# Projecting each unit of 128 rows directly instead of two units transposed, and a four-slot table of scatter indices

## The chip, the cores and the metric

The kernel runs on one core of a Trainium2 chip. The metric is the device time of one execution in microseconds (us); lower is better. The engines that matter are TensorE (PE in the profile; its weight loads are PEld), VectorE (DVE), ScalarE (ACT) and GpSimd (POOL). SyncE (SP) issues most of the DMAs, POOL the indirect ones. Each engine works through its own list in order, and semaphores tie the lists together. The program's output goes to memory in the last microseconds of the last stage.

## The reference

The input `x` has 64 sequences of 64 rows with 128 features, 4096 rows in all. Four layers follow one another, each added to `x` after a normalisation:

```
x = x + _L0_xattn_ref(_layernorm(x, axis=-1), ctx_2048, ...)
x = x + _L0_ffn_ref(_layernorm(x, axis=-1), ...)
x = x + _L1_xattn_ref(_layernorm(x, axis=-1), ctx_2048, ...)
x = x + _L1_ffn_ref(_layernorm(x, axis=-1), ...)
```

The change is in the third layer and in the fourth. The third is a cross attention with 16 heads of width 64 over 64 context rows and one null key and value:

```
out = jnp.einsum('bhij,bhjd->bhid', attn, v)
out = out.transpose(0, 2, 1, 3).reshape(b, -1, INNER)      # INNER = 1024
out = jnp.einsum('bnf,fd->bnd', out, Wout)                 # 1024 -> 128
mu = jnp.mean(out, axis=-1, keepdims=True)
var = jnp.var(out, axis=-1, keepdims=True)
out = (out - mu) * jax.lax.rsqrt(var + EPS) * ln_scale + ln_bias
```

The fourth sends every row through a shared network and through the two best of eight expert networks, weighted, and adds the results.

## The kernel before

There are four stages, `attention0`, `experts`, `attention1` and `sorted_experts`, one after another on every engine. A barrier stands between them.

In `attention1` a **unit** is 128 rows (two sequences), and there are 32. A **tick** is one turn of a loop over n that every engine runs; in tick n each engine takes up a different step of several units, so that a unit passes through the engines over about ten ticks. The order inside a tick is written out by hand at the end of each engine's block (lines 1344 to 1360 for ScalarE, 1491 to 1505 for TensorE, 1632 to 1650 for VectorE). Every matrix of 32-bit numbers is split into an upper part (`_hi`) and a rest (`_lo`), and one product is three products, hi·hi, hi·lo and lo·hi, by the helper `three` (lines 1368 to 1371). Each is a matmul with a weight load of its own.

TensorE makes, in each tick, the attention output of one unit (`values`, L1461, two halves), the scores of another (`scores`, L1433), queries and keys (`queries`, `keys`, 256 columns wide), values (`values_in`, 512 wide) and transposes. ScalarE copies the attention output out of the accumulators as `oT_hi` (`out_upper`, L1323), VectorE makes `oT_lo` from it (`out_lower`, L1579).

The output projection is made for a **pair** of units in every second tick (`project`, L1465): the stationary operand is a 128x128 block of `Wout`, the moving one is `oT` of both units, 256 columns, eight blocks, 24 matmuls. The result is transposed (features in the partitions). ScalarE copies it out and adds the null value's part, which is one number for each partition (`out_turned`, L1334). TensorE turns it back with two transposes (`turn_out`, L1488), and VectorE copies it to `y_sb` and takes the statistics (`read_y`, L1593, and `stats_y`, L1600 to L1606). The accumulator region `yT_ps` / `y_ps` lies in one bank with half of the attention output `o_ps`, so `values` waits for its readers.

The null value's part is made once, by the same 24 matmuls with `nv` as the moving operand, 128 columns.

In `sorted_experts` the rows are sorted by expert and worked in **jobs** of 512 rows: 8 groups for the shared network, then 23 **tiles** of sorted rows. A job has four steps c = 0 to 3. For a tile t VectorE copies ids and weights out of the gathered rows (`tail`, L2230), makes the row numbers for the scatter (`back`, L2233), and, three jobs later than t's tail, multiplies the result by the weights into `y_out` (L2224), which has two slots. GpSimd then issues four indirect DMAs for the tile (L1916), which read the indices in `back` and the rows in `y_out` and write to memory (`planes`); they count up the semaphore `added[t % 2]`. Before it writes `y_out` of tile t, VectorE waits for the DMAs of tile t-2. `back` has a slot for every tile.

The lines of VectorE's list that the change touches stand in this order in a job: the tail copy and `back` of tile t in step 2, `y_out` of tile t-3 in step 3.

## Time and profile before

| | us |
|---|---|
| median of 3 runs (lowest, highest) | 1528.49 (1523.43, 1531.16) |
| the profiled execution: time, span | 1531.16, 1529.3 |
| busy in the span: PE, PEld, DVE, ACT, POOL | 1274.5, 1052.8, 1012.4, 889.1, 619.6 |
| mean granted TensorE clock | 0.924 |

The span runs from the first to the last instruction. A busy TensorE is not one at its peak, since matmuls overlap: what a matmul costs in a stream is the distance from its start to the start of the next. In the page's strip of 40 slices (38.2 us each) the steady part of `attention1` is slices 21 to 29. There TensorE is busy nine tenths or more at full clock, VectorE and ScalarE five to seven tenths. In the steady part of the tiles, slices 36 to 38, TensorE is at nine tenths and the other three at six or seven. Between them lie slices in which the granted clock is at five to eight tenths.

### The profile page before, as it was taken

To read this page: it belongs to the slowest core of one execution; us is meant where nothing else is said; L and a number is where in the kernel's file an instruction comes from. 1 tells how busy PE (TensorE), PEld (TensorE's weight loads), DVE (VectorE), ACT (ScalarE), POOL (GpSimd) and SP (SyncE) were. 2 spreads that over 40 slices of the span, in tenths; PEclk is the share of its full clock that TensorE was granted. 3 is DMA by queue.
4 is the path that set the end of the run, shared out by engine and by line. 5 is a ranking of instruction groups with operands and counts; after the bars stand their busy time and mean duration, and the time that the engine had idled before them with its cause. 6 is when DMAs were issued, how large, how long until landed. Compare 5 with 4: busy or idle time off the path is not lost. (4 is left out here: it accounts for less than half of the span.)

```text
span 1529.3 us, 36918 instructions
## 1 busy us (share of the span) xinstructions
PE 1274.5 (83%) x13441; PEld 1052.8 (69%) x13441; DVE 1012.4 (66%) x2018; ACT 889.1 (58%) x1661; POOL 619.6 (41%) x680
## 2 busy tenths in 40 slices
PE   4888888299999999994899999999962767799980
PEld 3777776178777787783798888988851555577760
DVE  5888887566777668763356676666754765476662
ACT  3777777466566666653455666556632455577750
POOL 3222221145555555563223232332220665067771
PEclk9999999599999999997899999999985587799995
DMA  4222221332221322122100000000001221136746
GB/s 139 91 86 87 88 87 56 112 90 77 83 63 49 90 77 70 49 76 79 46 9 16 9 17 9 16 9 9 2 2 48 85 68 36 44 103 216 217 152 175
DMA packets 90357, 108.59 MB, mean 71 GB/s; under 512 B 15594, under 2 KB 57194, under 8 KB 90218
## 3 DMA queue, kind: packets, MB, share of 16 engines
q1 hardware_dynamic: 80906, 80.73, 17.7%
q0 software_dynamic: 9312, 26.03, 4.9%
q8 instruction: 84, 1.38, 0.4%
q14 instruction: 55, 0.45, 0.1%
HBM read 61.11 MB, written 29.82 MB: 59 GB/s over the span
## 5 line engine op out<-in xcount | busy, mean ns | idle before, releaser
L813 POOL TENSOR_TENSOR b_h_lo<-b_h,b_h_hi 128x512 fp32r<-128x512 f32 x168 | 216.5, 1293 | 179.9 <-ACT b_h_hi L837 179.4
L832 ACT ACTIVATE b_zg<-b_zg 128x512 f32<-128x512 f32 x168 | 97.6, 581 | 81.4 <-PE b_zg L876 81.2
L837 ACT ACTIVATE b_h_hi<-b_h 128x512 fp32r<-128x512 f32 x168 | 105.1, 626 | 67.0 <-DVE b_h L1041 66.8
L1041 DVE TENSOR_TENSOR b_h<-b_zg,b_uw 128x512 f32<-128x512 f32 x168 | 116.2, 691 | 32.0 <-ACT b_zg L832 26.7
L1916 POOL DMA_INDIRECT planes_dram<-d_y_out,d_back x92 | 96.3, 1046 | 80.9 <-DVE d_y_out L2224 58.9
L1034 DVE TENSOR_TENSOR b_uw<-b_zu,b_gw 128x512 f32<-128x512 f32 x128 | 88.2, 689 | 58.2 <-PE b_zu L876 51.0
L2193 DVE TENSOR_TENSOR d_h_lo<-d_h,d_h_hi 128x512 fp32r<-128x512 f32 x124 | 84.0, 696 | 37.5 <-ACT d_h_hi L1954 17.6
L1579 DVE TENSOR_TENSOR c_oT_lo<-c_oy,c_oT_hi 128x512 fp32r<-128x512 f32 x64 | 44.1, 689 | 94.1 <-ACT c_oT_hi L1323 94.1
L1240 POOL TENSOR_TENSOR c_prob<-c_prob,c_recip 128x512 f32<-128x512 f32 x64 | 65.4, 1043 | 99.3 <-DVE c_recip L1572 99.3
L314 POOL TENSOR_TENSOR a_qx<-a_qT,headmask 128x256 f32<-128x256 f32 x64 | 37.9, 613 | 147.0 <-ACT a_qT L349 147.0
L1229 POOL TENSOR_TENSOR c_c_hi<-c_craw,c_zero 128x256 fp32r<-128x256 f32 x32 | 19.7, 614 | 170.5 <-issue 164.2
L520 DVE TENSOR_REDUCE a_top<-a_score_ps 128x8 f32<-128x1024 f32 x64 | 78.0, 1219 | 16.1 <-PE a_score_ps L411 16.0
L1948 ACT ACTIVATE d_h<-d_z,d_b_tab 128x512 f32<-128x512 f32 x56 | 38.5, 688 | 83.7 <-PE d_z L1982 63.9
L1891 POOL DMA_INDIRECT rows_dram<-d_pay,d_dest x64 | 68.4, 1069 | 34.7 <-issue 18.4
L1369 PE MATMUL c_p<-c_c_hi,c_wk_hi 128*128 128x256 f32 x256 | 76.6, 299 | 5.0 <-ACT c_qx L1288 4.2
L524 DVE TENSOR_TENSOR a_prob<-a_score_ps,a_top 128x1024 f32<-128x1024 f32 x64 | 78.4, 1225 | 3.6
L420 PE MATMUL a_probT_ps<-identity,a_prob 128*128 128x128 f32 x512 | 69.3, 279 | 10.2 <-ACT a_prob L338 10.2
L1954 ACT ACTIVATE d_h_hi<-d_h 128x512 fp32r<-128x512 f32 x124 | 77.1, 623 | 0.0
L333 ACT ACTIVATE a_probT<-a_probT_ps 128x512 f32<-128x512 f32 x128 | 68.8, 589 | 11.6 <-PE a_probT_ps L420 11.6
L874 PE MATMUL b_zu<-b_x_hi,b_w_hi 128*128 128x512 f32 x168 | 67.6, 402 | 7.5 <-DVE b_uw L1034 7.5
L1370 PE MATMUL c_p<-c_c_lo,c_wk_hi 128*128 128x256 f32 x256 | 73.7, 288 | 0.0
L1371 PE MATMUL c_p<-c_c_hi,c_wk_lo 128*128 128x256 f32 x256 | 73.7, 288 | 0.0
(354 smaller groups left out, 4171.8 us busy)
## 6 DMA issues: line engine op xcount, KB each, us to landing
rows_dram<-a_blank SPq DMA_DIRECT2D x32, 520.0 KB
b_gw<-gates_dram SPq DMA_DIRECT2D x64, 256.0 KB, 3.8
d_up_slot<-d_up_tab POOLq DMA_DIRECT2D x15, 512.0 KB
d_down_slot<-d_down_tab POOLq DMA_DIRECT2D x15, 512.0 KB
d_xg<-rows_dram SPq DMA_DIRECT2D x23, 260.0 KB
b_gm<-gates_dram SPq DMA_DIRECT2D x32, 160.0 KB, 4.0
c_craw<-in_c_ctxT_dram SPq DMA_DIRECT2D x16, 256.0 KB, 2.9
d_pay<-planes_dram SPq DMA_DIRECT2D x16, 256.0 KB, 4.6
```

What stands on the lines that cost most here:

```text
L520: dve.tensor_reduce(by_band(top[:, b, :]), score_ps[:, :, b, :, :], AX.X, ALU.max).then_inc(max_done.sem, 1)
L524: dve.tensor_tensor(prob[:, b, :, :].rearrange("p (i t) k -> p i t k", t=2), score_ps[:, :, b, :, :], by_band(top[:, b, :]).unsqueeze(3).t ...
L813: pool.tensor_tensor(h_lo[:, m % HS, :], h[:, m % HF, :], h_hi[:, m % HS, :].bitcast(F32), ALU.subtract).then_inc(lo_done.sem, 1)
L832: act.activation(zg_ps[:, n % ZG, :], zg_ps[:, n % ZG, :], ACT.Silu).then_inc(sg_done.sem, 1)
L837: act.activation(h_hi[:, m % HS, :], h[:, m % HF, :], ACT.Copy).then_inc(hi_done.sem, 1)
L1034: dve.tensor_tensor(uw[:, n % 2, :], zu_ps[:, n % ZU, :], gate_tile(s), ALU.mult).then_inc(weighed.sem, 1)
L1041: dve.tensor_tensor(h[:, n % HF, :], zg_ps[:, n % ZG, :], uw[:, n % 2, :], ALU.mult).then_inc(h_done.sem, 1)
L1369: pe.matmul(dst, hi, m_hi, start=start, stop=False)
L1370: pe.matmul(dst, hi, m_lo, start=False, stop=False)
L1916: pool.indirect_dma_start(planes, bass.IndirectOffsetOnAxis(ap=back[:, t, u:u + 1], axis=0), y_out[:, t % 2, u, :], None).then_inc(added[t ...
L1954: act.activation(h_hi[:, q % HS, :], h[:, q % HF, :], ACT.Copy).then_inc(hi_done.sem, 1)
L2193: dve.tensor_tensor(h_lo[:, q % HS, :], h[:, q % HF, :], h_hi[:, q % HS, :].bitcast(F32), ALU.subtract).then_inc(lo_done.sem, 1)
```

## The change

Each unit is now projected by itself, in every tick. The operands change places: `oT` of the unit is the stationary one, a block of `Wout` the moving one, 128 columns, and the result has rows in the partitions, as `y_sb` wants it. So the transposes (`turn_out`), ScalarE's copy (`out_turned`) and `yT` fall away. The null value's part becomes a row of 128 numbers that is the same in every partition. VectorE copies it once to `y_null` and adds it as it reads each unit's result. `project` moves up in TensorE's tick, between the two halves of `queries`; `read_y` moves to the head of VectorE's tick, and statistics are taken for one unit at a time, with a one-element `memset` in place of a second piece of work between them. `roots` and `normalise_y` come one tick earlier. `oT_hi` and `oT_lo` keep two units in place of two pairs.

In `sorted_experts` the index table `back` shrinks from one slot for each of the 23 tiles to four, and a wait is added for tiles 4 and up: before the tail copy of tile t, VectorE waits for the scatters of tile t-4.

```diff
 # ScalarE
-            def out_turned(w):
...
-                    act.activation(yT[:, :], yT_ps, ACT.Identity, bias=y_null[:, 0:1]).then_inc(y_out.sem, 1)
 # TensorE
 def values(w, i):
                     if i == 0:
                         pe.wait_ge(lo_x.sem, lo_x.at(min(w + 6, UNITS)))
-                        pe.wait_ge(y_read.sem, y_read.at(max((w - 1) // 2, 0)))
                     else:
-                        pe.wait_ge(null_out, 1)
-                        pe.wait_ge(y_out.sem, y_out.at(w // 2))
+                        pe.wait_ge(y_read.sem, y_read.at(w))
 def project(w):
-                if is_unit(w) and w % 2 == 0:
...
-                    for r in range(PAIRS):
-                        m = three(yT_ps, wo_hi[:, r, :], wo_lo[:, r, :], cols(oT_hi, r), cols(oT_lo, r),
+                if is_unit(w):
+                    if w == 0:
...
+                        for r in range(PAIRS):
+                            m = three(y_ps[:, 1, :], nv_hi[:, :], nv_lo[:, :], wo_hi[:, r, :], wo_lo[:, r, :],
+                                      r == 0, r == PAIRS - 1)
+                        m.then_inc(null_made, 1)
+                        pe.wait_ge(null_out, 1)
+                    pe.wait_ge(lo_o.sem, lo_o.at(min(2 * (w + 1) + 1, LAST_Q)))
+                    pe.wait_ge(y_read.sem, y_read.at(w))
+                    rows = lambda t, r: t[:, w % 2, r, :, :].rearrange("p b q -> p (b q)")
                     for r in range(PAIRS):
+                        m = three(y_ps[:, w % 2, :], rows(oT_hi, r), rows(oT_lo, r), wo_hi[:, r, :], wo_lo[:, r, :],
                                   r == 0, r == PAIRS - 1)
                     m.then_inc(projected.sem, 1)
-            def turn_out(w):
...
-                        m = pe.transpose(y_ps[:, j, :], yT[:, j * P:(j + 1) * P], ident[:, :])
 # VectorE
 def read_y(w):
-                    dve.tensor_copy(y_sb[:, g % 2, j:j + 2, :], y_ps).then_inc(y_read.sem, 1)
...
+                    dve.tensor_tensor(y_sb[:, g % 2, j, :], y_ps[:, w % 2, :], y_null[:, :], ALU.add).then_inc(y_read.sem, 1)
+                    dve.wait_ge(y_read.sem, y_read.at(w + 1))
+                    link(dve.bn_stats(y_stats[:, w % 2, :], y_sb[:, g % 2, j, :]))
+                    dve.memset(scratch[:, :], 0.0)
+                    dve.bn_aggr(y_agg[:, g % 2, j, :], y_stats[:, w % 2, :]).then_inc(aggregated.sem, 1)
 # sorted_experts
-        back = sb("back", [P, TILES, GROUP], mybir.dt.int32)
+        back = sb("back", [P, 4, GROUP], mybir.dt.int32)
 # VectorE
                     t = k + 1 - FIRST
+                    if t >= 4:
+                        dve.wait_ge(added[t % 2], 16 * GROUP * ((t - 4) // 2 + 1))
                     dve.wait_ge(xg_in[t % 2], 16 * (t // 2 + 1))
                     link(dve.tensor_copy(tail[:, t % 4, :, :], xg[:, t % 2, :, 0:2]), t_step)
```

TensorE, before, where an even tick turns from the queries to the keys. A row names line, operation, out<-moving or stationary inputs, and columns; `c_oy` is the accumulator of the projection, and what an instruction waits for stands in brackets. Of the 24 matmuls of the block the first three and the last stand here.

```order
L1369 MATMUL c_p<-c_x_hi,c_wq_hi 128x256 [waits c_v_out,c_lo_x]
...
L1371 MATMUL c_p<-c_x_hi,c_wq_lo 128x256
L1369 MATMUL c_oy<-c_oT_hi,c_wo_hi 128x256 [waits c_y_read,c_lo_o]
L1370 MATMUL c_oy<-c_oT_lo,c_wo_hi 128x256
L1371 MATMUL c_oy<-c_oT_hi,c_wo_lo 128x256
...
L1369 MATMUL c_p<-c_c_hi,c_wk_hi 128x256 [waits c_q_out,c_lo_c]
```

TensorE, changed, the same place, now in every tick, even or odd.

```order
L1355 MATMUL c_p<-c_x_hi,c_wq_hi 128x256 [waits c_v_out,c_lo_x]
...
L1357 MATMUL c_p<-c_x_hi,c_wq_lo 128x256
L1355 MATMUL c_oy<-c_wo_hi,c_oT_hi 128x128 [waits c_y_read,c_lo_o]
L1356 MATMUL c_oy<-c_wo_lo,c_oT_hi 128x128
L1357 MATMUL c_oy<-c_wo_hi,c_oT_lo 128x128
...
L1355 MATMUL c_p<-c_x_hi,c_wq_hi 128x256 [waits c_v_out,c_lo_x]
...
L1355 MATMUL c_p<-c_c_hi,c_wk_hi 128x256 [waits c_q_out,c_lo_c]
```

The block has as many matmuls as before, is half as wide and comes twice as often. It now has six matmuls of the queries before it and six behind.

VectorE, changed, from the end of one tick of `attention1` into the next.

```order
L1554 TENSOR_TENSOR c_oT_lo<-c_oy,c_oT_hi 128x2x4x64 [waits c_hi_o]
L1513 TENSOR_REDUCE c_top<-c_s 128x2x8 [waits c_scored]
L1572 TENSOR_TENSOR c_y_sb<-c_oy,c_y_null 128x128 [waits c_resid,c_projected]
L1574 BN_STATS c_y_stats<-c_y_sb 128x6 [waits c_y_read]
L1575 MEMSET c_scratch 128x1 [waits c_y_step]
L1576 BN_AGGR c_y_agg<-c_y_stats 128x2
L1520 TENSOR_SCALAR c_top<-c_top 128x16 [waits c_p0,c_topped]
L1527 TENSOR_TENSOR c_prob<-c_s,c_top 128x2x8x64 [waits c_turned1,c_turned0,c_clipped]
```

Before, the four rows from L1572 to L1576 were not there: the clip of `top` followed the reduction directly.

VectorE, changed, one job of the tiles. Semaphores of this stage show the name of an earlier stage's that had the same number; `b_sw_w_pool` and `b_sw_w_hi` are `added[0]` and `added[1]` here.

```order
L2196 TENSOR_TENSOR d_y_out<-d_f,d_tail 128x512 [waits a_probT,b_sw_w_pool,a_turned]
L2165 TENSOR_TENSOR d_h_lo<-d_h,d_h_hi 128x512 [waits a_recip,a_oT_ps] x3
L2069 SCALAR_TENSOR_TENSOR d_x_lo<-d_t,d_norm_w,d_x_hi 128x512 [waits d_xhi]
L2204 COPY d_tail<-d_xg 128x8 [waits a_xnT_ps_done,b_sw_w_pool]
L2205 SCALAR_TENSOR_TENSOR d_pad<-d_tail,d_dummy 128x4 [waits a_sub]
L2207 SCALAR_TENSOR_TENSOR d_back<-d_pad,d_tail 128x4 [waits a_sub]
L2159 TENSOR_SCALAR d_h<-d_z,d_b_tab 128x512 [waits a_o,a_resid]
L2165 TENSOR_TENSOR d_h_lo<-d_h,d_h_hi 128x512 [waits a_recip,a_oT_ps]
L2196 TENSOR_TENSOR d_y_out<-d_f,d_tail 128x512 [waits a_probT,b_sw_w_hi,a_turned]
```

The order is the old one; the tail copy waits for one semaphore more.

## Rows read from the trace of the kernel before

**Rows 1.** Windows: us, busy us by engine, TensorE clock, DMA

```profile
800.00:1100.00 300.00, 298.46 (x4812) 267.11 (x4814) 201.37 (x394) 179.92 (x323) 93.25 (x106) 1.00 0.04 11
1345.00:1475.00 130.00, 119.93 (x572) 92.84 (x570) 89.32 (x177) 94.66 (x162) 93.06 (x101) 1.00 0.61 189
```

**Rows 2.** Timeline (start us, us): TensorE's wide block and its successor

```profile
941.11 0.28 PE L1369 MATMUL c_oy<-c_oT_hi,c_wo_hi 128*128 128x256 f32 x1
...
943.95 0.28 PE L1369 MATMUL c_p<-c_c_hi,c_wk_hi 128*128 128x256 f32 x1
```

**Rows 3.** Timeline: TensorE's product of the null value and its successor

```profile
769.49 0.22 PE L1369 MATMUL c_oy<-c_nv_hi,c_wo_hi 128*128 128x128 f32 x1
...
772.11 0.33 PE L1369 MATMUL c_p<-c_c_hi,c_wk_hi 128*128 128x256 f32 x1
```

**Rows 4.** Timeline: TensorE with and without the transposes of y

```profile
949.79 0.60 PE L1442 MATMUL c_t<-identity,c_prob 128*128 128x128 f32 x4
...
950.37 0.48 PE L1369 MATMUL c_p<-c_wv_hi,c_c_hi 128*128 128x512 f32 x1
...
960.88 0.60 PE L1442 MATMUL c_t<-identity,c_prob 128*128 128x128 f32 x4
961.23 0.48 PE L1369 MATMUL c_p<-c_wv_hi,c_c_hi 128*128 128x512 f32 x1
```

**Rows 5.** Timeline: TensorE in an odd tick, queries then keys

```profile
953.49 0.39 PE L1369 MATMUL c_p<-c_x_hi,c_wq_hi 128*128 128x256 f32 x1
...
954.91 0.28 PE L1371 MATMUL c_p<-c_x_hi,c_wq_lo 128*128 128x256 f32 x1
955.26 0.35 PE L1369 MATMUL c_p<-c_c_hi,c_wk_hi 128*128 128x256 f32 x1
```

**Rows 6.** Timeline: VectorE's subtraction and ScalarE's exponential in that tick

```profile
955.63 1.23 DVE L1552 TENSOR_TENSOR c_prob<-c_s,c_top 128x1024 f32<-128x1024 f32 x1
...
958.10 1.05 ACT L1309 ACTIVATE c_prob<-c_prob 128x1024 f32<-128x1024 f32 x1
```

**Rows 7.** Timeline: VectorE in two tiles of the sorted experts

```profile
1403.80 0.69 DVE L2224 TENSOR_TENSOR d_y_out<-d_f,d_tail 128x512 f32<-128x512 f32 x1
...
1409.11 0.16 DVE L2230 COPY d_tail<-d_xg 128x8 f32<-128x8 f32 x1
...
1410.85 0.68 DVE L2224 TENSOR_TENSOR d_y_out<-d_f,d_tail 128x512 f32<-128x512 f32 x1
```

**Rows 8.** Timeline: GpSimd's first and last scatter of two tiles

```profile
1404.76 1.21 POOL L1916 DMA_INDIRECT planes_dram<-d_y_out,d_back  x1 [1.38 <-DVE d_y_out L2224]
...
1409.15 0.96 POOL L1916 DMA_INDIRECT planes_dram<-d_y_out,d_back  x1 [0.30 <-issue]
...
1411.82 1.21 POOL L1916 DMA_INDIRECT planes_dram<-d_y_out,d_back  x1 [0.56 <-DVE d_y_out L2224]
...
1415.88 0.96 POOL L1916 DMA_INDIRECT planes_dram<-d_y_out,d_back  x1 [0.31 <-issue]
```

**Rows 9.** Timeline near the end: last scatter, and who waits for it

```profile
1486.85 0.96 POOL L1916 DMA_INDIRECT planes_dram<-d_y_out,d_back  x1 [0.30 <-issue]
...
1489.15 0.69 DVE L2224 TENSOR_TENSOR d_y_out<-d_f,d_tail 128x512 f32<-128x512 f32 x1 [4.35 <-DMA planes_dram<-d_y_out,d_back]
```

**Rows 10.** Timeline: tile 0's last scatter, tail copies of tiles 4 and 22

```profile
1342.79 0.95 POOL L1916 DMA_INDIRECT planes_dram<-d_y_out,d_back  x1 [0.30 <-issue]
1343.39 0.32 DVE L2230 COPY d_tail<-d_xg 128x8 f32<-128x8 f32 x1
...
1474.81 0.40 DVE L2230 COPY d_tail<-d_xg 128x8 f32<-128x8 f32 x1
```

**Rows 11.** Windows and timeline: two neighbouring stretches and TensorE's idle time

```profile
1223.90:1230.70 6.80, 4.50 (x24) 3.43 (x23) 4.71 (x12) 3.56 (x7) 5.28 (x6) 1.00 0.31 87
1230.70:1237.50 6.80, 6.03 (x20) 5.27 (x21) 4.26 (x14) 4.97 (x8) 1.58 (x2) 0.50 0.19 58
...
1231.47 0.35 PE L1995 MATMUL d_r<-d_rw,d_x_hi 128*128 128x16 f32 x1 [3.07 <-DVE d_x_lo L2097]
```

More of the change, by code:

```diff
@@ L1125, in attention1 @@
         probT = sb("probT", [P, 2, PAIRS, P])
-        oT_hi, oT_lo = split("oT", [P, 2, PAIRS, 2, 2, N])
+        oT_hi, oT_lo = split("oT", [P, 2, PAIRS, 2, N])
         y_sb = sb("y_sb", [P, 2, GROUP, C])
@@ L1264, in _ @@
         def _(act):
-            for m in (normed, hi_x, q_out, k_out, p0_done, exp_done, probT_out, hi_o, y_out, root_done):
+            for m in (normed, hi_x, q_out, k_out, p0_done, exp_done, probT_out, hi_o, root_done):
                 m.credit(act)
@@ L1346, in _ @@
                 queries_out(n + 1, 0)
-                roots(n - 4)
+                roots(n - 3)
                 queries_out(n + 1, 1)
-                out_turned(n - 3)
                 keys_out(n + 1, 0)
@@ L1364, in _ @@
         def _(pe):
-            for m in (turned_x, q_made, k_made, v_made, scored, *turned, valued, projected, y_turned):
+            for m in (turned_x, q_made, k_made, v_made, scored, *turned, valued, projected):
                 m.credit(pe)
@@ L1465, in project @@
             def project(w):
-                if w == -2:
-                    weights.wait(pe, len(jobs))
-                    pe.wait_ge(lo_o.sem, lo_o.at(1))
-                    for r in range(PAIRS):
-                        m = three(yT_ps[:, 0:P], wo_hi[:, r, :], wo_lo[:, r, :], nv_hi[:, :], nv_lo[:, :],
-                                  r == 0, r == PAIRS - 1)
-                    m.then_inc(null_made, 1)
-                if is_unit(w) and w % 2 == 0:
-                    p = w // 2
-                    pe.wait_ge(lo_o.sem, lo_o.at(min(2 * (w + 2) + 1, LAST_Q)))
-                    pe.wait_ge(y_read.sem, y_read.at(p))
-                    cols = lambda t, r: t[:, p % 2, r, :, :, :].rearrange("p w b q -> p (w b q)")
-                    for r in range(PAIRS):
-                        m = three(yT_ps, wo_hi[:, r, :], wo_lo[:, r, :], cols(oT_hi, r), cols(oT_lo, r),
+                if is_unit(w):
+                    if w == 0:
+                        weights.wait(pe, len(jobs))
+                        pe.wait_ge(lo_o.sem, lo_o.at(3))
+                        for r in range(PAIRS):
[6 more added lines that the diff above has]
+                    rows = lambda t, r: t[:, w % 2, r, :, :].rearrange("p b q -> p (b q)")
+                    for r in range(PAIRS):
+                        m = three(y_ps[:, w % 2, :], rows(oT_hi, r), rows(oT_lo, r), wo_hi[:, r, :], wo_lo[:, r, :],
                                   r == 0, r == PAIRS - 1)
                     m.then_inc(projected.sem, 1)
-            def turn_out(w):
-                if is_unit(w) and w % 2 == 0:
-                    pe.wait_ge(y_out.sem, y_out.at(w // 2 + 1))
-                    pe.wait_ge(lo_o.sem, lo_o.at(min(2 * (w + 2) + 2, LAST_Q)))
-                    for j in range(2):
-                        m = pe.transpose(y_ps[:, j, :], yT[:, j * P:(j + 1) * P], ident[:, :])
-                    m.then_inc(y_turned.sem, 1)
             for n in ticks:
@@ L1632, in _ @@
             for n in ticks:
+                read_y(n - 3)
                 clip(n)
@@ L1642, in _ @@
                 values_out(n, 0)
-                read_y(n - 4)
-                stats_y(n - 4)
                 next_stats(n - 7)
@@ L2232, in step @@
                                                   op0=ALU.is_equal, op1=ALU.mult), t_step)
-                    dve.scalar_tensor_tensor(out=back[:, t, :], in0=pad[:, :], scalar=-1.0, in1=tail[:, t % 4, :, 0],
+                    dve.scalar_tensor_tensor(out=back[:, t % 4, :], in0=pad[:, :], scalar=-1.0, in1=tail[:, t % 4, :, 0],
                                              op0=ALU.add, op1=ALU.add).then_inc(tail_done.sem, 1)
```

51 lines of the change are left out of this document (18 added, 33 removed).

## The prediction

> **What bounds the kernel now.** I read four views in this order: the busy time of two stretches, TensorE's timeline in `attention1`, the timelines of VectorE and GpSimd in the tiles, and the windows in which TensorE's clock changes.
>
> The reader is to see first that TensorE is the bound in both places that the change touches. In 300 us of `attention1` it is busy 298.46 us at full clock, VectorE 201.37, ScalarE 179.92, GpSimd 93.25; in 130 us of the tiles 119.93 us, or 92% [rows 1]. So what is added to TensorE's list in `attention1` is paid in full, and what is added to VectorE's or taken from ScalarE's is free up to their slack. In the tiles the bound is nearly as tight, at 7.30 us a job: from the tail copy of tile 4 (1343.39) to that of tile 22 (1474.81) is 131.42 us for 18 jobs [rows 10].
>
> **TensorE in attention1.** The wide block of 24 matmuls takes from 941.11 to the first key matmul at 943.95: 2.84 us, 118 ns each [rows 2]. The narrow block has a twin in the kernel before: the null value's product is 24 matmuls of 128 columns, split and accumulated in the same way, and takes from 769.49 to 772.11: 2.62 us, 109 ns each [rows 3]. Half the columns save 8%. Here the operands change places, but both are 128x128, so I take 2.62 us.
>
> - Added: 32 blocks x 2.62 = 83.8 us.
> - Removed: 16 blocks x 2.84 = 45.4 us.
> - Removed: the transposes of y. From the probabilities' transposes to the next value matmul is 0.58 us with them (949.79 to 950.37) and 0.35 without (960.88 to 961.23) [rows 4]: 0.23 x 16 = 3.7 us.
> - Removed: a stall in odd ticks. There the keys follow the queries at once and wait until ScalarE has copied the first half of them out: 954.91 to 955.26 is 0.35 us where 0.12 is the pace [rows 5], so 0.23 x 16 = 3.7 us. In even ticks the wide block hides that copy; now a block stands there in every tick.
>
> Together +31.0 us. The null product stays 24 matmuls. New is that TensorE waits for VectorE to copy it once, between 0 and 1 us; I take +0.5. At the stage's end ScalarE's copy, the turn and one of two statistics leave the last chain, but three narrow blocks stand where two wide ones stood: between -3 and +3 us, I take -0.5.
>
> **What the new order makes wait.** Queued behind VectorE's wait for the projection are the clip and the subtraction of the scores, and ScalarE's exponential waits for these. In an odd tick the queries begin at 953.49 and half of them are done six matmuls later, at 954.20; a narrow block would end at 956.8. Behind it stand an add of 128 columns, the statistic's three short instructions and the clip. A copy of 8 columns takes 0.16 us and an operation on 512 takes 0.69 [rows 7]; I take 1.4 us for the five with their waits, an estimate. The subtraction takes 1.23 [rows 6], so it would end near 959.4. The exponential started at 958.10, behind the copy of the second half of the attention output [rows 6]; that comes 2.62 - 0.23 = 2.4 us later, so at 960.5. Slack is left, about 1 us, and the wait costs nothing. If the cover were gone, each 0.5 us a tick would be 16 us. TensorE's new wait for `read_y` ahead of the second half of `values` has the rest of the queries and a half of the keys between (18 matmuls, 2.1 us) and is met. ScalarE has slack enough [rows 1] that losing `out_turned` gives nothing.
>
> **The added wait in the tiles.** This is the larger surprise of the diff. The tail copy of tile t now waits for the scatters of tile t-4, whose `y_out` was written only in the last step of the job before. Follow one: `y_out` starts at 1403.80 [rows 7], GpSimd's first scatter at 1404.76, the last ends at 1409.15 + 0.96 = 1410.11 [rows 8]. The next tail copy starts at 1409.11 [rows 7], before the last scatter has even been issued. How long the landing takes after that shows once: the last scatter of tile 20 ends at 1487.81, and the write that waits for it starts at 1489.15, 1.34 us later [rows 9].
>
> So a loop closes, and it is longer than a job:
>
> - `y_out` to the first scatter: 0.96 us [rows 7, 8].
> - four scatters: 5.35 us in one tile, 1411.82 to 1416.84 or 5.02 us in the next [rows 8]; mean 5.19.
> - landing: 1.34 us.
> - tail copy to the next `y_out`: 1409.11 to 1410.85, 1.74 us [rows 7].
>
> Sum 9.23 us against 7.30: +1.93 us a job. Tile 4 meets the wait first: tile 0's last scatter ends at 1343.74 and lands at 1345.08, against a tail copy at 1343.39: +1.7 us. The 18 jobs up to tile 22 add 34.7. Behind tile 22's tail copy nothing changes, as GpSimd has no arrears then, so the whole is +36.4 us. Queued behind the waiting copy on VectorE are the bias of step 3, three h_lo and the next x_lo, for which TensorE waits; so TensorE idles what the loop is longer.
>
> The Trainium skill (DMA: Bandwidth & Descriptors, Anatomy of one DMA) puts the fixed part of a DMA from GpSimd at about 2.0 us, most of it the receipt of the last write. Taken from the end of the issue in place of the measured 1.34, that would make the loop 9.9 us and the term about 12 us more.
>
> Two things can lengthen the loop: landings in a stretch where the DMA engines are 61% busy [rows 1], while the one measured fell where they had little to do, and the clock. The first I bound by 0 and 0.5 us a job. The second is the first rival. I take +4 us for both.
>
> **The sum.** 31.0 + 0.5 - 0.5 + 36.4 + 4 = +71 us. On the profiled execution (1531.16 us, a span of 1529.3 and 1.9 around it) that gives 1602. It was the slowest of the three runs, 2.7 us above the median, so on the median of 1528.49 it is 1600 us. I forecast 1600, with its own range of 1586 to 1614.
>
> **Rivals.**
>
> - *The clock falls in the tiles.* TensorE needs about 6.7 us of a job (92% of 7.30) and would idle 2.5 of 9.23, some 2 of them in one piece. In the groups phase it worked 4.50 of 6.80 us at 2.4 GHz, sat idle for 3.07, and the next stretch was granted 0.50, 1.2 GHz [rows 11]. For: the share of work would be like that one. Against: the gap is shorter, and at half clock half the time TensorE still needs only about 9 us a job. If it stays low for longer, a job takes 10.5 to 11 us, and that adds 18 x 1.3 to 1.8, or 23 to 32 us: 1623 to 1632. Chance 17%.
> - *Narrow matmuls are cheaper.* If a matmul costs by its columns, half of 118 ns, a block is 1.42 us and `attention1` comes to 45.4 - 52.8 = -7 us; the whole is 1562. For: 118 ns for 256 columns. Against: rows 3, the same shape in the same stream. Chance 5%.
>
> The Trainium skill (TensorE: Matmul & The Clock Gate, Back-to-back issue gap) has 81 ns a matmul for a stream of load and matmul at 128 columns, longer than the columns alone. By it the block would be 1.94 us and the total 1578; the trace has 109 ns.
>
> - *The wait in the tiles is met.* If GpSimd issued a tile's scatters in 3.3 us or the loop had slack that I don't see, only `attention1` is left: 1560. Against: the last scatter is issued after the tail copy starts, in the trace before. Chance 6%.
> - *VectorE's chain becomes the bound in attention1.* If the add, the statistics and the links take 2.4 us and not 1.4, the exponential is late and each tick grows, by 0.5 to 1 us: 1616 to 1632. Chance 6%.
> - *Not slower at all.* Place: the 32 blocks. Mechanism: TensorE streams narrow products at the rate of their columns and so is done sooner with every unit. It decides from 1.65 us a block ((45.4 + 3.7 + 3.7) / 32, 69 ns a matmul), which alone only makes `attention1` the shorter by up to 7 us. To carry the kernel it would also need the wait of the previous rival met; then 1521. Chance 2%.
>
> **How the numbers follow.** Forecast 64%, the rivals 17, 5, 6, 6 and 2. The range takes in the clock's case to its middle and, below, the cheaper landing and part of the stalls: 1574 to 1630. Left out are the two cases near 1560, the last rival and the far end of the clock's. A change of 0.5% (7.6 us) is about what a measurement of this kernel tells from none. Slower by more than that holds in all cases but the last: 98%. The last is shared, 1% within, 1% faster.
>
> **What would show it.** In the timeline of `attention1`: a block of 24 matmuls of 2.6 us in each tick, ticks all of about 13.3 us instead of 10.9 and 13.7 in turn, no gap ahead of the keys, the exponential released as before. In the tiles: VectorE's tail copy with idle time of about 2 us ahead of it, ended by the DMA of `planes_dram`, 19 times; jobs of 9.2 us; TensorE at 7 tenths. The forecast is wrong if a narrow block takes under 2 us, if the jobs stay near 7.3 us, or if the clock's row shows half for long in the tiles.

## The result and the profile after

The changed kernel took 1593.13 us (median, 1590.39 to 1598.86) against 1528.01 for the kernel before on the same chip (1523.43 to 1531.16): a ratio of 1.0438, 95% interval 1.0403 to 1.0476. That is +65.1 us on the medians. Its profiled execution took 1600.99 us with a span of 1599.2; it was the longest of the changed kernel's executions, so the traces differ by a little more than the medians do: 1599.2 - 1529.3 = 69.9 us. The forecast was +71 on the profiled execution and 1600 on the median.

The page of the changed kernel: the span, the engines' busy time and TensorE's clock in 40 slices.

```profile
span 1599.2 us, 37671 instructions
...
PE 1319.0 (82%) x13793; PEld 1093.6 (68%) x13793; DVE 1014.3 (63%) x2067; ACT 888.0 (56%) x1646; POOL 616.5 (39%) x680
...
PEclk9999999699999999988999999999955787999995
```

To find where 69.9 us went, mark the same instructions in both timelines and subtract. The marks: the first and the last scores of `attention1`, VectorE's first statistic of the next stage (L157), the tail copies of tiles 0 and 22, and the end.

| stretch | before, us | after, us | difference |
|---|---|---|---|
| start to first scores | 745.15 | 744.32 | -0.8 |
| first to last scores | 376.16 | 401.35 | +25.2 |
| last scores to the next stage's statistic | 43.11 | 51.06 | +8.0 |
| from there to the tail copy of tile 0 | 148.36 | 149.91 | +1.6 |
| tail copies 0 to 22 | 162.03 | 199.21 | +37.2 |
| to the end of the span | 54.49 | 53.35 | -1.1 |

**TensorE in attention1.** The timeline of TensorE (start us, us): a narrow block, the second half of the queries, the keys. It answers to [rows 2, 5].

```profile
939.66 0.22 PE L1355 MATMUL c_oy<-c_wo_hi,c_oT_hi 128*128 128x128 f32 x1
...
942.29 0.33 PE L1355 MATMUL c_p<-c_x_hi,c_wq_hi 128*128 128x256 f32 x1
...
943.03 0.28 PE L1355 MATMUL c_p<-c_c_hi,c_wk_hi 128*128 128x256 f32 x1
```

942.29 - 939.66 = 2.63 us a block. The keys start without the idle 0.23 us of [rows 5]. The starts of the scores are 13.07 us apart, 13.57 in each fourth tick; before they were 10.86 and 13.60 in turn (13.92 in each fourth). The next view has the busy time of two stretches, as [rows 1]: us of the window, then PE, PEld, DVE, ACT and POOL busy, granted clock, DMA share, GB/s.

```profile
800.00:1100.00 300.00, 299.33 (x4779) 272.18 (x4769) 189.23 (x395) 163.90 (x291) 90.36 (x104) 1.00 0.04 11
1380.00:1540.00 160.00, 123.71 (x551) 91.48 (x550) 84.45 (x172) 92.83 (x155) 86.92 (x98) 0.97 0.49 152
```

In `attention1` TensorE is busy to 99.8% at full clock: what was put on it is paid. In the tiles it fell from 92% to 77%: there something else is the bound, and the clock stayed at 0.97.

**The tiles.** The timeline of VectorE and GpSimd in one tile, as [rows 7, 8], and the wait of another.

```profile
1397.14 0.68 DVE L2196 TENSOR_TENSOR d_y_out<-d_f,d_tail 128x512 f32<-128x512 f32 x1
1398.10 1.16 POOL L1888 DMA_INDIRECT planes_dram<-d_y_out,d_back  x1 [4.00 <-DVE d_y_out L2196]
...
1402.10 0.96 POOL L1888 DMA_INDIRECT planes_dram<-d_y_out,d_back  x1 [0.30 <-issue]
...
1404.35 0.17 DVE L2204 COPY d_tail<-d_xg 128x8 f32<-128x8 f32 x1 [2.36 <-DMA planes_dram<-d_y_out,d_back]
...
1406.10 0.68 DVE L2196 TENSOR_TENSOR d_y_out<-d_f,d_tail 128x512 f32<-128x512 f32 x1
...
1429.18 0.96 POOL L1888 DMA_INDIRECT planes_dram<-d_y_out,d_back  x1 [0.30 <-issue]
...
1433.16 0.17 DVE L2204 COPY d_tail<-d_xg 128x8 f32<-128x8 f32 x1 [4.17 <-DMA planes_dram<-d_y_out,d_back]
```

The tail copy, which in [rows 7] had no idle time ahead of it, now stands 2.36 us and is ended by the DMA of the scatters. The loop: 0.96 us to the first scatter, 4.96 for the four (1398.10 to 1403.06), 1.29 to land, 1.75 to the next y_out, together 8.96. GpSimd now idles 4.00 us ahead of its scatters, so it isn't the bound either: the bound is the ring of all four. In the last two rows the landing took 1433.16 - 1430.14 = 3.02 us; such late landings, of 2.85 to 3.02 us, came in 3 of the 19 jobs, and one of 2.12. The waits between 1350 and 1580 (us in total, times, longest):

```profile
DVE d_tail L2204 <- DMA planes_dram<-d_y_out,d_back: 47.7, 19, 4.2
```

**The end of attention1.** Timeline of TensorE after the last scores, with the statistic that opens the next stage. The blocks of the last three units begin at 1157.83, 1169.91 and 1178.33.

```profile
1145.67 1.11 PE L1419 MATMUL c_s<-c_kx,c_qx 64*64 64x64 f32 x64
...
1157.83 0.40 PE L1355 MATMUL c_oy<-c_wo_hi,c_oT_hi 128*128 128x128 f32 x1 [1.44 <-DVE c_oT_lo L1554]
...
1162.72 0.41 PE L1357 MATMUL c_oy<-c_wo_hi,c_oT_lo 128*128 128x128 f32 x1
...
1196.73 0.21 DVE L157 TENSOR_TENSOR d_s_tmp<-x_stats 128x32 f32<-128x32 f32 x1
```

The window over these blocks:

```profile
1158.00:1185.00 27.00, 21.20 (x176) 19.80 (x176) 5.34 (x19) 4.33 (x7) 3.42 (x3) 0.50 0.00 1
```

From its first row to the end of its last, the block takes 1162.72 + 0.41 - 1157.83 = 5.30 us at a granted clock of 0.50, the level of 1.2 GHz. The block before it, at full clock, took 2.89 by the same measure (1147.96 to 1150.85). So half clock costs three blocks 2.4 us each, 7.2 in all. The end of the stage also scatters from one execution to the next: with the same attention code it was 52.83, 52.23 and 50.88 us in runs 1, 3 and 4 below, and with the code of the kernel before 41.82 in run 2. The growth of 8.0 us is therefore one value out of 7.8 to 11.0.

### The profile page after: what moved, and what is told of

Its sections match the earlier page's. It is cut to its first block and busy times, and to the rows that moved or that the text cites. A ratio compares the mean times of both kernels' runs of the same rounds, so it can differ in the third digit from the quotient of the medians.

```text
span 1599.2 us, 37671 instructions
## 1 busy us (share of the span) xinstructions
PE 1319.0 (82%) x13793; PEld 1093.6 (68%) x13793; DVE 1014.3 (63%) x2067; ACT 888.0 (56%) x1646; POOL 616.5 (39%) x680
## 5 line engine op out<-in xcount | busy, mean ns | idle before, releaser
L1285 ACT ACTIVATE c_qx<-c_p 128x512 f32<-128x512 f32 x64 | 38.2, 598 | 112.2 <-PE c_p L1357 111.9
L1355 PE MATMUL c_oy<-c_wo_hi,c_oT_hi 128*128 128x128 f32 x256 | 72.7, 284 | 6.4 <-DVE c_oT_lo L1554 6.0
L1356 PE MATMUL c_oy<-c_wo_lo,c_oT_hi 128*128 128x128 f32 x256 | 73.8, 288 | 0.0
```

Source lines behind the costliest of these rows:

```text
L1355: pe.matmul(dst, hi, m_hi, start=start, stop=False)
L1356: pe.matmul(dst, hi, m_lo, start=False, stop=False)
```

## The experiments

Each was timed beside the kernel before on the same chip; a ratio is always to the kernel before.

**1. The attention part alone.** The changed kernel with a slot for each tile and no added wait:

```
-        back = sb("back", [P, 4, GROUP], mybir.dt.int32)
+        back = sb("back", [P, TILES, GROUP], mybir.dt.int32)
...
-                    if t >= 4:
-                        dve.wait_ge(added[t % 2], 16 * GROUP * ((t - 4) // 2 + 1))
...
```

> The attention part of the change alone: narrow projection in every tick, but the table of rows has a slot for each of the 23 tiles again and VectorE waits for no scatter. Theory (the two costs add up): after 1593.1 less the 37.2 us that the stretch of the tiles grew by (tail copies 0 to 22: 162.0 us before, 199.2 after) = 1556, so a ratio to before of about 1.018; the tiles' stretch back at 162 us, 7.3 us a job, attention's stage still 480.8 us long. Rival A (the tile loop is slow for another reason, such as the colder start of the stage after half-clock attention): the wait goes but the jobs stay over 8 us, time above 1575. Rival B (the wait had hidden part of attention's loss): under 1545.

Measured: 1563.43 us, ratio 1.0239 (1.0222 to 1.0256), 7 us above the expected number. That number took 37.2 us off, what the tiles had grown by in one trace; between the medians of the two kernels lie 29.7. First to last scores is 401.32 us and the end of the stage 52.83, against 401.35 and 51.06 in the changed kernel; the tail copies are 7.30 us apart, 160.6 in all:

```profile
1400.16 0.40 DVE L2202 COPY d_tail<-d_xg 128x8 f32<-128x8 f32 x1
1407.46 0.16 DVE L2202 COPY d_tail<-d_xg 128x8 f32<-128x8 f32 x1
```

**2. The wait alone.** The kernel before with four slots and the added wait:

```
-        back = sb("back", [P, TILES, GROUP], mybir.dt.int32)
+        back = sb("back", [P, 4, GROUP], mybir.dt.int32)
...
+                    if t >= 4:
+                        dve.wait_ge(added[t % 2], 16 * GROUP * ((t - 4) // 2 + 1))
...
```

> The other half alone: the kernel before with a table of four slots and the wait for the scatters of the tile four back. Theory: before 1528 + 37 = 1565, ratio 1.024; the wait appears in 19 jobs, each 9.0 us instead of 7.3, and attention's stage stays at 448 us. Rival A (attention's change is what makes the scatters or jobs later): the loop is met without loss and the time stays within 5 us of 1528. The two ratios less 1, of this run and of the run with the full table, should sum to 0.044 if the costs are additive, within 0.004.

Measured: 1561.78 us, ratio 1.0224 (1.0204 to 1.0245). Attention is untouched (376.15 us from first to last scores, where before has 376.16), the tiles took 194.2 us instead of 162.0, and the row of the waits says where:

```profile
DVE d_tail L2232 <- DMA planes_dram<-d_y_out,d_back: 44.5, 19, 3.3
```

The two halves less 1 sum to 0.0463 and the whole is 0.0438 (0.0403 to 0.0476): additive within what these runs can tell. In this execution 18 of the 19 jobs with a wait took 8.92 to 9.05 us and one 9.94; in the profiled one of the changed kernel four took 9.88 to 10.78. Those four, 5.9 us over 9.04 in sum, are why its trace shows +37.2 us and this one +32.2. The wait's own price is 19 jobs of 9.04 less 7.30, 33 us, and late landings add to it from one execution to another.

**3. Five slots.** The wait stays in the program, but for the tile five back:

```
-        back = sb("back", [P, 4, GROUP], mybir.dt.int32)
+        back = sb("back", [P, 5, GROUP], mybir.dt.int32)
...
-                    if t >= 4:
-                        dve.wait_ge(added[t % 2], 16 * GROUP * ((t - 4) // 2 + 1))
+                    if t >= 5:
+                        dve.wait_ge(added[(t - 5) % 2], 16 * GROUP * ((t - 5) // 2 + 1))
...
```

> The changed kernel with five slots in the table instead of four: the wait stands in every job from the fifth tile on, but for the scatters of the tile five back. Theory (only the loop tail copy, y_out, scatters, landing, next tail copy costs, because with four slots the waited-for scatters are the ones just issued): the scatters waited for were issued a whole job of 7.3 us earlier and have landed, so no idle time and the same time as with the full table, about 1556 (ratio 1.018 +- 0.002). Rival (waiting on a scatter's semaphore costs something by itself, in VectorE's sequencer or by breaking up its queue): 19 waits still cost 0.1 to 0.5 us a job, 1558 to 1566. Rival (landings of several us under load): the wait is still ended by the DMA in most jobs, over 1570.

Measured: 1561.35 us, ratio 1.0216 (1.018 to 1.0253), the same as with the full table. No wait of a tail copy is left in the trace:

```profile
1404.14 0.40 DVE L2204 COPY d_tail<-d_xg 128x8 f32<-128x8 f32 x1
1411.43 0.16 DVE L2204 COPY d_tail<-d_xg 128x8 f32<-128x8 f32 x1
```

A wait that is met costs nothing that shows. One slot more is worth all of the wait's price.

**4. Four slots, the wait behind y_out.** Is it the number of slots, or the wait's place? The tail copy stays; the wait and the two operations that write the table go into step 3, behind `y_out` in VectorE's queue:

```
                     t = k + 1 - FIRST
+                    dve.wait_ge(xg_in[t % 2], 16 * (t // 2 + 1))
+                    link(dve.tensor_copy(tail[:, t % 4, :, :], xg[:, t % 2, :, 0:2]), t_step)
+                if FIRST <= k + 1 < JOBS and c == 3:
+                    t = k + 1 - FIRST
                     if t >= 4:
                         dve.wait_ge(added[t % 2], 16 * GROUP * ((t - 4) // 2 + 1))
-                    dve.wait_ge(xg_in[t % 2], 16 * (t // 2 + 1))
-                    link(dve.tensor_copy(tail[:, t % 4, :, :], xg[:, t % 2, :, 0:2]), t_step)
                     link(dve.scalar_tensor_tensor(out=pad[:, :], in0=tail[:, t % 4, :, 0], scalar=0.0, in1=dummy[:, t % 2, :],
                                                   op0=ALU.is_equal, op1=ALU.mult), t_step)
...
```

> The changed kernel with its four slots and its wait, but wait and table write (pad, back) moved from the third step of a job to the fourth, behind the write of y_out on VectorE; the tail copy stays where it was. Theory (the loss came from the loop: the wait stood ahead of y_out, and y_out starts the next scatters): now the wait is for scatters issued a job of 7.3 us earlier, and 0.96 + 4.96 + 1.29 = 7.2 us is what they need, so the wait is met or costs some tenths of a us that nobody waits for; jobs of 7.3 us, the same time as with the full table, 1563 +- 3, ratio 1.023. Rival (four slots are too few wherever the wait stands): jobs stay between 8 and 9 us and the time near 1590.

Measured: 1560.96 us, ratio 1.0239 (1.0213 to 1.0265), as the full table has it; 21 of the 22 jobs took 7.3 us. VectorE and GpSimd in one job:

```profile
1397.47 0.21 DVE L2202 COPY d_tail<-d_xg 128x8 f32<-128x8 f32 x1
1397.48 0.96 POOL L1888 DMA_INDIRECT planes_dram<-d_y_out,d_back  x1 [0.30 <-issue]
1398.98 0.68 DVE L2196 TENSOR_TENSOR d_y_out<-d_f,d_tail 128x512 f32<-128x512 f32 x1
1399.72 0.16 DVE L2207 SCALAR_TENSOR_TENSOR d_pad<-d_tail,d_dummy 128x4 f32<-128x4 f32 x1
```

The scatter issued at 1397.48, for which the copy would have stood, belongs to the tile whose slot is written at 1399.72; by then it has landed, and y_out has gone ahead. In four of the jobs VectorE stood 1.1 to 1.5 us ahead of the table write, and these jobs too were 7.3 us long, since y_out no longer waited behind it. Same slots, same semaphore, same value: only the place in the queue decides.

**5. Half the moving columns.** With the full table, each narrow product in two of 64 columns:

```
-                    for r in range(PAIRS):
-                        m = three(y_ps[:, w % 2, :], rows(oT_hi, r), rows(oT_lo, r), wo_hi[:, r, :], wo_lo[:, r, :],
-                                  r == 0, r == PAIRS - 1)
+                    for at in (0, C // 2):
+                        f = slice(at, at + C // 2)
+                        for r in range(PAIRS):
+                            m = three(y_ps[:, w % 2, f], rows(oT_hi, r), rows(oT_lo, r), wo_hi[:, r, f], wo_lo[:, r, f],
+                                      r == 0, r == PAIRS - 1)
```

> The kernel with the full table, with each narrow product cut into two of 64 moving columns, the same 128 x 128 stationary operand loaded for each: 48 products a block instead of 24, the same arithmetic. Theory (a product of this kind costs about 0.109 us for its own load of 128 x 128 weights, whatever moves behind it, up to about 128 columns): a block takes 48 x 0.109 = 5.2 us instead of 2.63, 32 blocks + 83 us, and some of it at half clock, so 1640 to 1650 (ratio 1.075 to 1.08). Rival (the price goes by the moving columns): a block stays at 2.6 us and the time at 1556. Between (a product costs its load overlapped by half, 0.08 us): a block of 3.9 us, 1597.

Measured: 1746.06 us, ratio 1.143 (1.1387 to 1.1473), 100 us above the theory's number. A block of 48, and two windows of the stage:

```profile
1057.09 0.19 PE L1355 MATMUL c_oy<-c_wo_hi,c_oT_hi 128*128 128x64 f32 x1
...
1062.36 0.38 PE L1355 MATMUL c_p<-c_x_hi,c_wq_hi 128*128 128x256 f32 x1
```

```profile
840.00:860.00 20.00, 20.00 (x232) 18.84 (x231) 7.68 (x16) 6.20 (x11) 2.04 (x2) 0.74 0.01 2
1040.00:1060.00 20.00, 20.00 (x259) 18.81 (x259) 8.34 (x16) 7.12 (x13) 4.91 (x7) 0.91 0.01 2
```

The block is 5.27 us at a granted clock of 1.00, 110 ns a product: half the columns again, and the price is the same. So far the theory holds and both rivals fall. The rest is the clock: the block at 844.64 took 7.45 us at a granted clock of 0.69. The mean clock is 0.74 and 0.91 in stretches in which TensorE shows no idle time at all (20.00 of 20.00 us), with ticks of 20.5 and 17.3 us where a full clock would give 13.07 + 2.64 = 15.7. So this version pays a second time, through the clock. The Trainium skill (TensorE: Matmul & The Clock Gate, LDWEIGHTS) says that loading the stationary operand takes as long as it has columns, by its formula 107 ns for 128. These runs agree, with 105 to 110 ns a product whatever moved behind the load up to 128 columns.

**6. The same product in 16 instead of 24.** wo_hi and wo_lo side by side, 256 columns moved behind one load of oT_hi, 128 behind oT_lo:

```
+            def both(r, hi):
+                pe.matmul(y_ps, hi, wo[:, r, :, :].rearrange("p n f -> p (n f)"), start=r == 0, stop=False)
...
-                        m = three(y_ps[:, w % 2, :], rows(oT_hi, r), rows(oT_lo, r), wo_hi[:, r, :], wo_lo[:, r, :],
-                                  r == 0, r == PAIRS - 1)
+                        both(r, rows(oT_hi, r))
+                    for r in range(PAIRS):
+                        m = pe.matmul(y_ps[:, 0:C], rows(oT_lo, r), wo_hi[:, r, :], start=False, stop=r == PAIRS - 1)
```

> The kernel with the full table, with the projection cut another way: wo_hi and wo_lo stand side by side, so that one product of oT_hi moves both (256 columns), and one of oT_lo moves wo_hi (128 columns): 16 products a block instead of 24, the same arithmetic; VectorE adds the two halves in PSUM with one more operation of some 0.3 us. Theory (a product of 256 columns 0.118 us as in the block before, one of 128 columns 0.109 us): a block of 8 x 0.118 + 8 x 0.109 = 1.82 us instead of 2.63, so full ticks of 12.3 us instead of 13.07, and 32 x 0.81 = 26 us less than with the full table alone: 1563 - 26 = 1537, ratio 1.006. Rival A (the price goes by moving columns in all, 384 in both cuttings): a block stays 2.6 us, no gain, 1563. Rival B (the slack of about 1 us in VectorE's chain is used up by the added operation and its wait): ticks of 12.6 to 12.8 us, 1545 to 1555.

Measured: 1528.03 us, ratio 1.0008 (0.9993 to 1.0023): the whole of attention's loss is gone, 35 us and not 26. The eight wide products, the eight narrow ones, and what follows:

```profile
954.66 1.07 PE L1455 MATMUL c_oy<-c_wo,c_oT_hi 128*128 128x256 f32 x8
955.57 1.00 PE L1474 MATMUL c_oy<-c_wo,c_oT_lo 128*128 128x128 f32 x8
956.41 0.33 PE L1360 MATMUL c_p<-c_x_hi,c_wq_hi 128*128 128x256 f32 x1
```

0.91 and 0.84 us, 114 and 105 ns each: 1.75 us a block, ticks of 12.19 instead of 13.07, first to last scores 376.5 instead of 401.3. That is 24.8 us. The end of the stage gives another 8.6 (44.25 against 52.83), the part that the expectation had left out. There the last four blocks took 3.73, 5.38, 5.38 and 5.38 us with 24 products (run 1), at a granted clock of 0.75 and then 0.50; with 16 they take 2.05, 3.67, 2.05 and 3.67, and only two of them ran at 0.50. That is 8.4 us. Why the clock came back between them isn't shown. VectorE's added operation was hidden.

**7. VectorE's slack.** In `read_y`, one or three operations of 128 x 512 that nobody reads, on the kernel with the full table:

```
+                    for i in range(3):
+                        dve.tensor_tensor(spare[:, i, :, :], ln_w[:, :].unsqueeze(1).to_broadcast([P, GROUP, C]),
+                                          ln_b[:, :].unsqueeze(1).to_broadcast([P, GROUP, C]), ALU.add)
                     link(dve.bn_stats(y_stats[:, w % 2, :], y_sb[:, g % 2, j, :]))
```

> The kernel with the full table, with one added VectorE operation of 128 x 512 elements (some 0.69 us by the nearest row) behind the read of the projection in each tick, ahead of the subtraction that the exponentials wait for. Theory (the chain of VectorE has 1.08 us of slack before ScalarE would wait): no change in the ticks, 13.07 us, and 1563 +- 3. Rival (the chain was just met, with the read moved ahead of it): each tick 0.5 to 0.7 us longer, 32 x 0.6 = 1582.

> The same with three such operations, some 2.07 us in each tick. Theory (slack of 1.08 us): the exponentials wait 1.0 us in each tick and the whole tick grows by about that, 14.1 us, so 32 x 1.0 = 32 us more than with the full table, 1595. Rival (VectorE's chain is not on the path within several us): no change, 1563. Rival (no slack at all): 32 x 2.07 = 66 us more, 1629.

Measured: 1564.38 us with one (ratio 1.0232, 1.0209 to 1.0256), 1570.46 with three (1.0289, 1.0265 to 1.0314). One is free, as the slack said. Three, 1.90 us in most ticks by the trace, cost 7 us where 32 were expected. VectorE and ScalarE with three:

```profile
961.68 1.23 DVE L1528 TENSOR_TENSOR c_prob<-c_s,c_top 128x1024 f32<-128x1024 f32 x1
...
962.94 1.06 ACT L1307 ACTIVATE c_prob<-c_prob 128x1024 f32<-128x1024 f32 x1 [0.66 <-DVE c_prob L1528]
...
965.54 1.09 ACT L1314 ACTIVATE c_probT<-c_t 128x512 f32<-128x512 f32 x2 [0.16 <-PE c_t L1429]
```

The exponential does wait, 0.66 us here and 0.88 in another of four ticks, near the 0.8 by which 1.90 exceeds the slack of 1.08; but ScalarE takes that out of its own idle time before it is due at c_probT, and most ticks stay at 13.07 to 13.14, or 13.56 where ScalarE has a table to load. Five of the ticks, one in four, grow to 14.6. In these GpSimd works on `y_sb` at the same time:

```profile
917.41 1.29 POOL L1248 TENSOR_TENSOR c_y_sb<-c_y_sb,c_ln_w 128x512 f32<-128x512 f32 x1
...
917.95 3.60 DVE L1576 TENSOR_TENSOR c_spare<-c_ln_w,c_ln_b 128x512 f32<-128x512 f32 x3
918.78 1.61 POOL L1250 TENSOR_TENSOR c_y_sb<-c_y_sb,c_ln_b 128x512 f32<-128x512 f32 x1
...
923.34 1.06 ACT L1307 ACTIVATE c_prob<-c_prob 128x1024 f32<-128x1024 f32 x1 [2.36 <-DVE c_prob L1528]
...
924.83 0.33 PE L1365 MATMUL c_oy<-identity,c_xn 128*128 128x128 f32 x1 [1.18 <-ACT c_xn L1271]
```

The three added operations take 3.60 us there instead of 1.90. The exponential is 2.36 us late, and now TensorE waits for ScalarE too, 1.18 us. Five such ticks of 1.55 us more are 7.7 us of this trace. So the cost comes from the length that the added operations have beside GpSimd, not from a late exponential in every tick. A slack ends not where the next engine starts to wait but where TensorE does.

**8. Unread matmuls at the stage's end.** 128 x 512 products into PSUM that the queries and keys no longer use, in TensorE's idle places of the last ticks:

```
+            def keep_busy(n, count):
+                if UNITS - 1 <= n < UNITS + 3 and (n >= UNITS or count == 5):
+                    pe.wait_ge(v_out.sem, v_out.at(2 * UNITS))
+                    for i in range(count):
+                        pe.matmul(p_ps[:, 0, :], wv_hi[:, 0, 0:P], wv_hi[:, 1, 0:512], start=True, stop=True)
             for n in ticks:
+                keep_busy(n, 8)
                 values(n - 2, 0)
                 scores(n)
+                keep_busy(n, 5)
```

> The kernel with the full table, with matmuls that nobody reads (128 x 512, into the PSUM banks that queries and keys no longer use) in TensorE's idle places of the last four ticks of attention: five behind the scores in ticks 31 to 34, eight at the head of ticks 32 to 34. Theory (the end of the stage is 7.9 us longer than before because three of its four blocks run at half clock, 5.1 us instead of 2.6, after TensorE had idled): with the clock kept at 1.00 those blocks take 2.6 us again, 7.5 us less, of which the added matmuls may give back 1 to 3: 1557 to 1559, and the time from the last scores to the next stage falls from about 50 us to 43 to 45. Rival (the clock falls all the same, or its low level there comes from something else than idling): the added matmuls run at half clock and cost 3 to 10 us more, 1566 to 1573. Rival (the end is bound by the chain of ScalarE and VectorE): no change.

Measured: 1551.41 us, ratio 1.016 (1.0136 to 1.0183), 12 us less than with the full table alone. A block of the end, and the clock:

```profile
1157.67 0.33 PE L1355 MATMUL c_oy<-c_wo_hi,c_oT_hi 128*128 128x128 f32 x1
...
1160.29 0.28 PE L1357 MATMUL c_oy<-c_wo_hi,c_oT_lo 128*128 128x128 f32 x1
```

```profile
1150.00:1160.00 10.00, 8.64 (x113) 7.14 (x111) 6.21 (x16) 4.61 (x7) 3.28 (x3) 1.00 0.01 2
1160.00:1170.00 10.00, 9.01 (x115) 7.43 (x113) 2.51 (x8) 2.28 (x4) 1.27 (x2) 1.00 0.01 2
```

The clock stays at 1.00 and the block is 2.9 us (1160.29 + 0.28 - 1157.67). The end of the stage is 44.62 us instead of 52.83: 8.2 us (6.3 to 8.2 over the traces of the same attention code), which shows that half clock made most of the loss there. The other 4 us between the medians are of the order by which runs of these kernels scatter, and I don't explain them.

**9. The same for the kernel before, and a mended change.** Three more runs look for a version that beats both.

> The kernel before with the same unread matmuls in the last ticks of attention. Theory (its last two wide blocks took 4.9 and 4.6 us by the trace instead of 2.84, at a clock partly halved): the end of the stage is 3 to 4 us shorter, 1524, ratio 0.9975. Rival (what the added matmuls cost is as much as they give back, since before has only two blocks there): within 1.5 us of 1528.

Measured: 1522.8 us, ratio 0.9979 (0.9962 to 0.9996). The kernel before with the unread matmuls, then without them:

```profile
1130.00:1140.00 10.00, 8.73 (x111) 7.35 (x111) 3.29 (x13) 3.55 (x7) 3.73 (x4) 1.00 0.01 2
1140.00:1150.00 10.00, 7.49 (x73) 6.13 (x71) 3.19 (x11) 1.23 (x3) 0.00 (x0) 0.98 0.00 0
```

```profile
1130.00:1140.00 10.00, 7.17 (x66) 6.48 (x66) 2.76 (x8) 3.64 (x6) 1.48 (x3) 0.74 0.00 1
1140.00:1150.00 10.00, 6.54 (x88) 6.07 (x88) 2.87 (x8) 1.25 (x3) 2.50 (x2) 0.66 0.01 2
```

The clock rises from 0.74 and 0.66 to 1.00 and 0.98 and the end of the stage falls from 43.11 to 40.84 us. Against the 41.82 us that the same code needed in run 2 that is only 1.0, so 1.0 to 2.3 us came where 3 to 4 were expected. It is the only version that beats the kernel before, by 0.2%, with an interval that just leaves out no change. The second adds a move of the values in odd ticks:

```
                 project(n - 4)
+                if n % 2:
+                    values(n - 2, 1)
                 keys(n, 0)
-                values(n - 2, 1)
+                if n % 2 == 0:
+                    values(n - 2, 1)
```

> The same, and in odd ticks of attention the products of probabilities and values (second half) go ahead of the keys, which stalled 0.23 us there for ScalarE to empty the queries' bank. Theory: 16 x 0.23 = 3.7 us less than with the unread matmuls alone, odd... even pairs of ticks of 24.2 us instead of 24.5: 1520, ratio 0.995. Rival (the keys' products are now 0.7 us later, the exponentials with them, and the stall comes back elsewhere in the tick): no gain, 1524.

Measured: 1524.69 us, ratio 0.9993 (0.998 to 1.0007): no gain over the unread matmuls alone. It has these matmuls too, and its interval doesn't leave out no change, so the 0.2% above is not firm. Half of the pairs of ticks went from 24.46 to 24.20 us as expected, but the others, with the table load, went from 24.84 to 24.91, and one tick of this execution took 1.4 us more. The stall came back in part, as the rival said; the rest is below what these runs resolve.

> All three mends of the changed kernel at once: the projection in 16 products with 256 and 128 moving columns, the unread matmuls in the last four ticks, the table of four slots with its wait behind y_out. Theory (the effects add): with the wide moving alone and a full table 1528; the unread matmuls take 2 to 4 us off, as its blocks in the end ran at a clock between 0.6 and 0.85; the moved wait costs nothing: 1525, ratio 0.998. Rival (the moved wait costs 0.2 us a job at the faster pace): 1529.

Measured: 1526.92 us, ratio 1.0009 (0.9993 to 1.0024). With its products regrouped, its wait moved and the unread matmuls added, the change costs nothing that can be measured and needs a table of four slots. Against the kernel before with the same unread matmuls (0.9979) it is still about 0.3% behind, at the edge of what the intervals tell apart, and its end of the stage is 42.51 us against 40.84. The measured 1527 lies between the theory's 1525 and the rival's 1529 and decides nothing between them.

## Why the prediction was right, and where a step was off

The two mechanisms and their places were right, and run 1 and run 2 show each of them alone. That the total of +71 came so near to the measured 65.1 us is in part luck: between the medians attention alone cost 35.4 us (run 1) where 31.0 were forecast, and the wait alone 33.8 (run 2) where 36.4 and 4 for late landings and the clock were.

- **The narrow block, 2.62 us from the null value's product.** Right: 2.63. Runs 5 and 6 show why the row could be trusted: up to 128 moving columns a product costs its load, so the rival of cheap narrow products had no ground, at 128 columns or at 64.
- **Together +31.0 in attention1.** Measured 25.2 + 8.0 - 0.8 = 32.4, but with two terms off that partly cancel. In the ticks it was 0.84 us a tick (26.15 a pair against 24.46; 0.90 where a table is loaded) where 0.97 stood in the sum: the four groups of key matmuls in a pair, which I had taken as unchanged, take 1.45 or 1.46 us each instead of 1.51, 1.50, 1.58 and 1.50, the counted stall of 0.23 not included. Why they are shorter the rows don't say.
- **The stage's end, "between -3 and +3 us, I take -0.5".** This step failed. I had priced its narrow blocks at 2.62 us, full clock. Measured is +8.0. The prediction also put three narrow blocks there; four start behind the last scores, three of them at half clock. The blocks already counted in the 31.0 are 4 x 2.62 - 2 x 2.84 - 2 x 0.23 = 4.3 of it; the term itself was +3.7, beyond its own upper bound, and 3.4 to 6.7 over the other traces of the same code. In its place the runs show the clock: three blocks at 5.3 us cost 7.2, while keeping the clock up in the kernel before saves its own end 1.0 to 2.3 (run 9), and run 8 takes 8.2 us back by keeping the clock up. I had the row of a halved clock in hand [rows 11] and looked for it in the tiles only.
- **The null handoff, 0 to 1 us.** Right: 0.38 us.
- **VectorE's chain in attention1 costs nothing, slack about 1 us.** Right: the slack was 1.08 us (subtraction over at 958.24, exponential at 959.32). That each 0.5 us without cover would be 16 us was wrong: run 7 made the exponential 0.66 or 0.88 us late in two ticks of four, and these kept their length within 0.1 us; it paid 7 us in all, in the five ticks in which the exponential was 2.36 us late.
- **The loop in the tiles, 9.23 us a job.** Right in every link but one: 0.96, 1.29 and 1.75 as predicted within 0.05, but the four scatters take 4.96 and not 5.19, with GpSimd idle before them. Regular jobs took 9.04, so the term was mis-sized by a tenth: 36.4 forecast, 19 x 1.74 = 33 measured. With the 4 us of the next item it was 40.4, and the tiles grew by 37.2 in one trace and 32.2 in the other. Runs 2, 3 and 4 show the cause from three sides.
- **+4 us for late landings and the clock.** Measured 5.9 in the profiled execution, 0.9 in run 2: single landings of 2 to 3 us instead of 1.3, not a spread over all jobs.
- **The clock's rival in the tiles.** It didn't come: 0.97 over 160 us. Its mechanism showed twice: TensorE waited 3.20 us up to 1435.05 and 3.04 us up to 1529.65, behind late landings, and the clock was 0.50 from 1434.4 to 1441.2 and from 1530.0 to 1533.4. A third such wait, of 3.21 us up to 1500.96, left it at 1.00.

The exponential's rows, from the timeline of the changed kernel, as [rows 6]:

```profile
957.01 1.23 DVE L1527 TENSOR_TENSOR c_prob<-c_s,c_top 128x1024 f32<-128x1024 f32 x1
...
959.32 1.05 ACT L1306 ACTIVATE c_prob<-c_prob 128x1024 f32<-128x1024 f32 x1
```

The Trainium skill (DMA: Bandwidth & Descriptors, Anatomy of one DMA) has about 2.0 us of fixed time for a DMA from GpSimd; counted from the end of the issue, the landings here took 1.3 us in 15 of 19 jobs, 2.1 in one and about 3 in three, so the measured row was the better term for the regular job. Counted from the start of the last issue it is 0.96 + 1.29 = 2.25 us.

## What to carry to other kernels

When a buffer is made smaller, draw the ring that its new wait closes, through every queue it stands in, and compare its length with the period: the price is the excess times the number of turns, and moving the wait behind the instruction that feeds the ring can make it zero. To know what a slack is worth, follow the delay to the engine that bounds the stage, and look at every kind of tick. Price matmuls by the number of loads and not by moving columns as long as these are few (up to 128 here), and put several right-hand sides behind one load. Price the drain of a stage at the clock that it will have there.

## What the runs showed of the hardware that I had not expected

- A product with 128 x 128 weights cost 110 ns with 64 moving columns, 105 to 110 with 128 and 114 to 118 with 256, at full clock; at 0.50 one with 128 cost (1162.72 - 1157.83) / 23 = 213 ns.
- With the 64-column products the granted clock stood between 0.74 and 0.91 in most of the stage although TensorE's rows show next to no idle time. What asked for it the runs don't tell: no experiment here separates the short products from the rest of the tick.
- Scatters of 0.96 us issue landed 1.3 us after the last issue in most jobs and 3.0 us after it in a few, with no sign in GpSimd's row.
- A VectorE addition of 128 x 512 took 0.69 us alone and 1.31 and 1.77 us while GpSimd multiplied and added on a 128 x 512 buffer (run 7, in each of five ticks). Why, no run here separates.
